# A gated cross-attention and routed-adapter block: the next batch's statistics moved behind the routing, two of four spread blocks copied by VectorE, another order of key blocks, of PSUM banks and of y's low halves

## The chip, the cores and the metric

One core of one Trainium2 chip. The metric is the device time of one execution in microseconds (us). Engines are named as the profile names them: PE is TensorE (PEld its weight loads), DVE is VectorE, ACT is ScalarE, POOL is GpSimd, SP is SyncE, which here only issues DMAs.

## What is computed

Eight batches of 256 tokens of width 512 pass through a gated cross-attention and then a gated feed-forward part whose adapters are chosen per token:

```python
q = rms_norm(layernorm(x), q_norm_w); k = rms_norm(ctx, k_norm_w); v = ctx
q, k = rope(q), rope(k)                       # 16 query heads of 32, 4 key heads
attn = softmax(causal(q @ k.T / sqrt(32)))
x = x + tanh(g_xattn) * (attn @ v) @ w_out.T
y = layernorm(x)
vecs = einsum('arh,bsh->bsar', A, y)          # 64 adapters of rank 16
routes = one_hot(top_4(norm(vecs))).sum() / 4
v = einsum('bsa,bsar->bsr', routes, vecs)
delta = einsum('bsa,ajr,bsr->bsj', routes, B, v)
x = x + tanh(g_ffn) * (y @ W.T + bias + delta)
```

## The kernel before

The program is software-pipelined over batches. In step i three batches are in work: stage A is the attention of batch i, stage F the feed-forward part of batch i-1, stage N the rotated queries and keys of batch i+1, and X stands for the load of and the statistics for batch i+2 (`statistics(n + 1)`, ten small DVE instructions behind four `bn_stats`). `run` calls the steps: -1 ("NX"), 0 ("ANX"), 1 to 5 in a hardware loop ("FANX", called middle steps below), 6 ("FAN"), 7 ("FA"), 8 ("F").

Each engine has its own program, written out by hand in `step`; engines wait for each other on counting semaphores. There is no scheduler: what stands ahead of an instruction in its engine's program runs ahead of it. Products that need float32 accuracy are split in a high and a low half (`q_hi`/`q_lo`, `yT_hi`/`yT_lo`, `v_hi`/`v_lo`, `u_hi`/`u_lo`): ACT writes the high half out of a PSUM bank, DVE then writes the low half as the bank minus the high half.

PSUM has six banks in rotation and two accumulators `acc`. `UNITS` lists every piece of TensorE work that needs a bank, in order; the place in that list modulo six is its bank (`bank_of`), and `held_before` finds the unit that had this bank last. `take` makes PE wait until that unit's bank has been read, and `READ` says which semaphore tells it. So the order of `UNITS`, apart from the order in which PE works, decides what PE waits for.

In a middle step PE does, in this order: four times four score blocks and one block of adapter vectors (`vecs`); part of `base` (y @ W); the squared norms and their transpose (`normT`), on which DVE's routing waits (`route`); score blocks transposed (`st`), the routing mask spread over the ranks (`spread`, four blocks, L519); the attention sums and values of the first 128 queries (`pv` 0 and 1); transposes of the next batch's rotated queries and keys (`qkT`); `pv` 2 and 3 (L536), which wait for POOL's causal masks (`masked`, L1130); `vsum` (L554); then from `project(0)` on without another engine's work between: two output projections (12 matmuls each), `delta_high`, `y_transposed` and `delta_low`. `tile_of` says which key block and query block the n-th `st` unit is.

DVE does in a middle step: the maxima of the scores (`maxima_of`, L869) with the rotation of the next queries between them, `rotate_keys`, `route` (L877 to L890), `choose` (L900, the vectors times the spread mask, then three sums L905 to L909), the softmax denominators and quotients, `low_keys`, `low_queries` (L959, semaphore `q_lo_ready`), `spread_v`, `residual`, `statistics` (L801 to L817), `result` (L994) and the low halves of y (L1082). ACT copies the spread blocks out of PSUM (L749) and does the exponentials (L697). POOL masks the eight diagonal blocks (L1130). SP loads `x_next` and `ctx_next` (L331, L333) for stage X.

Of the kernel before, what the change touches and what calls it, by code (L numbers as in the profile page):

```python
# [13 lines left out]
P = 128  # L14
# [32 lines left out]
def _unit_order():  # L47
    u = []
    for v in range(4):
        u += [("A", "scores", 4 * v + k) for k in range(4)] + [("F", "vecs", v)]  # L50
    u += [("A", "maxT", 0), ("F", "ssq", 0), ("F", "normT", 0)]
    u += [("A", "st", n) for n in range(4)]
    u += [("F", "maskT", 0)] + [("A", "st", n) for n in range(4, 6)]
    u += [("F", "spread", v) for v in range(4)] + [("A", "st", n) for n in range(6, 12)]
    u += [("A", "pv", 0), ("A", "pv", 1), ("N", "qkT", 0), ("N", "qkT", 1), ("N", "qkT", 2)]
    u += [("A", "pv", 2), ("A", "pv", 3), ("F", "vsum", 0)]

    u += [("A", "yT", 0), ("A", "yT", 1), ("A", "proj", 0), ("A", "proj", 1)]
    return u
# [23 lines left out]
def build(nc, a):  # L83
    ctx = ExitStack()
    with ctx:
# [99 lines left out]
        def bank(kind, n):  # L185
# [12 lines left out]
            spread_ready=4, o_hi_ready=2, v_hi_ready=1, q_hi_ready=2, k_hi_ready=1,  # L198

            yT_lo_ready=2, maxed=32, norms_taken=1, routed=1, stat_step=10, q_step=8, k_step=5, q_roped=2, k_roped=1, picked=4,  # L200
# [57 lines left out]
        def wait_all_split(eng):  # L258
# [9 lines left out]
                "spread": lambda n: ("spread_ready", n + 1),  # L268
# [10 lines left out]
        def tile_of(u):  # L279

            return (u, 0, 0) if u < KV else ((u - KV) // 2, 1 - (u - KV) % 2, 1)
# [47 lines left out]
        def _(sp):  # L329
            def load_x(n):  # L330
                sp.dma_start(x_next[:, :, :], a["x"][n].rearrange("(t p) c -> p t c", p=P)  # L331
                             ).then_inc(S["x_loaded"], 16)
                sp.dma_start(ctx_next[:, :, :], a["ctx"][n].rearrange("(t p) c -> p t c", p=P)  # L333
                             ).then_inc(S["ctx_loaded"], 16)
# [9 lines left out]
            def step(i, here, before):  # L344
# [32 lines left out]
                if "X" in here and "F" in here:  # L377
                    wait(sp, "k_roped", i + 1)
                    load_x(i + 2)
# [305 lines left out]
        def _(act):  # L685
# [4 lines left out]
            def step(i, here, before):  # L690
# [55 lines left out]
                if "F" in here:  # L746
                    for v in range(4):
                        wait(act, "spread_done", f, v + 1)
                        nc.scalar.copy(spread[:, 2 * v:2 * v + 2, :],  # L749
                                       bank("spread", v)[:, :].rearrange("p (k t) -> p k t", k=2)  # L750
                                       ).then_inc(S["spread_ready"], 1)
# [43 lines left out]
        def _(dve):  # L795
# [98 lines left out]
            def choose(f, add):  # L894
                for v in range(4):
                    wait(dve, "spread_ready", f, v + 1)
                    if v == 0:
                        wait(dve, "vecs_ready", f)
# [91 lines left out]

            def result(f, t):
# [6 lines left out]
            def step(i, here, before):  # L998
# [36 lines left out]
                if "F" in here:  # L1035
                    route(f)
                    choose(f, "A" in here)
# [36 lines left out]
                if "F" in here and "X" in here:  # L1074
                    statistics(n + 1)
                if "F" in here:
                    result(f, 0)
                if "A" in here:
                    for t in range(TILES):
                        wait(dve, "yT_hi_ready", i, t + 1)  # L1080
                        cols = slice(t * P, (t + 1) * P)
                        dve.tensor_tensor(yT_lo[:, :, cols],  # L1082
                                          bank("yT", t)[:, :].rearrange("p (c q) -> p c q", c=CHUNKS),
                                          yT_hi[:, :, cols].bitcast(F32), ALU.subtract
                                          ).then_inc(S["yT_lo_ready"], 1)
# [9 lines left out]
        def _(pool):  # L1095
            def step(i, here, before):
# [27 lines left out]
                if "A" in here:  # L1124
                    for u in range(8):
# [3 lines left out]
                        settled_wait(pool, "exp_done", i, 5 + 2 * g if t else g + 1)  # L1129
# [87 lines left out]
```

## Time and profile before

| | |
|---|---|
| median of 3 runs | 487.39 us (486.79 to 487.55) |
| the profiled execution | 487.68 us, of which the span is 485.9 us |
| PE busy | 436.7 us, 90% |
| DVE busy | 388.2 us, 80% |
| ACT, POOL busy | 153.1 us, 132.1 us |
| mean granted TensorE clock | 0.989 |

The profiled execution stands 0.29 us above the median. A middle step takes 53.0 us, and by the records PE is busy for all but 0.6 us of it; but a matmul's end is modelled, so a short wait of PE shows as a larger distance between two starts and not always as idle time. Times inside a step are read below in the middle step that begins at 237 us and ends at 290 us.

### The profile page before, as it was taken

How to read it: one execution, taken by the hardware profiler on the slowest of the kernel's cores; microseconds unless marked ns; L12 is line 12 of the kernel's file. 1: busy time of each engine (PE TensorE's matmuls, PEld its weight loads, DVE VectorE, ACT ScalarE, POOL GpSimd, SP SyncE). 2: the span in 40 equal slices, each digit the busy share in tenths (PEclk: the TensorE clock that was granted, in tenths of full speed). 3: DMA queues.
4: the chain of work that ended last, by engine and by line, in shares of the span. 5: the costliest groups of instructions: out<-in, count | busy, mean ns of one | idle time of the engine just before them, and what ended most of it. 6: DMA issues, size and time to landing. Idle time of an engine off the chain costs nothing.

```text
span 485.9 us, 8506 instructions
## 1 busy us (share of the span) xinstructions
PE 436.7 (90%) x2678; PEld 332.2 (68%) x2678; DVE 388.2 (80%) x1129; ACT 153.1 (32%) x295; POOL 132.1 (27%) x128
## 2 busy tenths in 40 slices
PE   0246877999999999999999999999999999999997
PEld 0134247856796588848896679758885799568875
DVE  5979988869896989879996989698987974596062
ACT  0453531371026401370127202550227112710320
POOL 3474653050222223051404032222205111502100
PEclk9999897999999999999999999999999999999999
DMA  6875263011521053103511152105400351000001
GB/s 208 313 163 194 98 152 81 31 57 42 141 78 55 0 132 127 40 16 81 135 43 55 38 130 91 55 0 120 136 7 1 77 141 45 2 2 37 8 1 43
DMA packets 23445, 38.59 MB, mean 79 GB/s; under 512 B 4672, under 2 KB 11968, under 8 KB 23424
## 3 DMA queue, kind: packets, MB, share of 16 engines
q1 hardware_dynamic: 21888, 33.74, 25.2%
q10 hardware_dynamic: 1152, 4.19, 2.3%
q0 software_dynamic: 384, 0.39, 0.4%
q8 instruction: 11, 0.18, 0.2%
q14 instruction: 10, 0.08, 0.1%
HBM read 18.25 MB, written 4.19 MB: 46 GB/s over the span
## 4 chain that ended last, share of the span: by engine, by line
PE 48%; issue 20%; DVE 15%; POOL 8%; ACT 6%; DMA 2%; PEldq 0%; SPq 0%; PEld 0%; POOLq 0%; DVEq 0%; ACTq 0%
PE bank L416 21%; PE acc L416 13%; PE bank L442 6%; POOL probs L1130 4%; ACT probs L697 4%; POOL r_rms L1139 3%; PE bank L536 2%; PE bank L467 2%; DVE stats L801 2%; ACT spread L749 1%; DMA vecs<-in_kw 1%; PE bank L503 1%; DVE yT_lo L1082 1%; DVE roped L841 1%; DVE x_out L994 1%
## 5 line engine op out<-in xcount | busy, mean ns | idle before, releaser
L1130 POOL TENSOR_SCALAR_AFFINE_SELECT probs<-probs 128x512 f32<-128x512 f32 x64 | 53.2, 862 | 126.0 <-ACT probs L697 125.9
L869 DVE CUSTOM_DVE_ANT_0 probs<-bank,const 128x128 f32<-128x128 f32 (+1 forms) x256 | 74.1, 351 | 9.5 <-PE bank L442 8.1
L697 ACT ACTIVATE probs<-bank 128x512 f32<-128x512 f32 x96 | 50.9, 675 | 25.3 <-PE bank L503 25.3
L721 ACT ACTIVATE probs<-bank 128x512 f32<-128x512 f32 x32 | 19.1, 598 | 109.4 <-PE bank L416 109.4
L442 PE MATMUL bank<-k_stack,q_stack 96*128 96x256 f32 x256 | 42.6, 310 | 10.4 <-PEq L438 6.7
L1139 POOL TENSOR_TENSOR r_rms<-r_rms,minus_half 128x1 f32<-128x1 f32 x16 | 21.5, 1345 | 108.4 <-DVE r_rms L983 108.4
L442 PEld LDWEIGHTS bank<-k_stack,q_stack 96*128 96x128 f32 x256 | 36.9, 210 | 15.1 <-PEq L438 7.6
L416 PE MATMUL bank<-yT_hi,w_a_hi 128*128 128x256 f32 x256 | 41.6, 285 | 0.0
L416 PE MATMUL bank<-yT_hi,w_a_lo 128*128 128x256 f32 x256 | 41.1, 283 | 0.0
L416 PE MATMUL bank<-yT_lo,w_a_hi 128*128 128x256 f32 x256 | 41.0, 283 | 0.0
L787 ACT CAST yT_hi<-bank 128x512 fp32r<-128x512 f32 x16 | 9.4, 587 | 97.0 <-PE bank L427 97.0
L503 PE MATMUL bank<-q_stack,k_stack 97*128 97x512 f32 x96 | 36.3, 470 | 3.3 <-DMA q_stack<-minus_max 2.8
L900 DVE TENSOR_TENSOR vecs<-vecs,spread 128x512 f32<-128x512 f32 x32 | 20.0, 685 | 23.4 <-ACT spread L749 23.4
L416 PEld LDWEIGHTS bank<-yT_hi,w_a_hi 128*128 128x128 f32 x256 | 35.4, 191 | 0.7 <-DVE maxima L869 0.4
L416 PEld LDWEIGHTS bank<-yT_lo,w_a_hi 128*128 128x128 f32 x256 | 35.2, 191 | 0.0
L416 PEld LDWEIGHTS bank<-yT_hi,w_a_lo 128*128 128x128 f32 x256 | 35.2, 191 | 0.0
L416 PE MATMUL acc<-w_b_hi,u_hi 128*128 128x512 f32 x128 | 34.3, 390 | 0.1
L416 PE MATMUL acc<-w_b_lo,u_hi 128*128 128x512 f32 x128 | 34.3, 389 | 0.0
L416 PE MATMUL acc<-w_b_hi,u_lo 128*128 128x512 f32 x128 | 33.3, 402 | 0.0
L1121 POOL TENSOR_TENSOR x_out<-x_res,gated_bias 128x1024 f32<-128x1024 f32 x8 | 20.4, 2548 | 36.2 <-DMA out<-x_out 19.6
L503 PEld LDWEIGHTS bank<-q_stack,k_stack 97*128 97x128 f32 x96 | 18.2, 205 | 16.0 <-ACT spread L749 8.0
L416 PEld LDWEIGHTS acc<-w_b_hi,u_hi 128*128 128x128 f32 x128 | 23.9, 188 | 5.5 <-DVE u_hi L947 0.5
(129 smaller groups left out, 837.7 us busy)
## 6 DMA issues: line engine op xcount, KB each, us to landing
q_stack<-vecs SPq DMA_DIRECT2D x96, 128.0 KB, 2.4
x_next<-in_x SPq DMA_DIRECT2D x8, 512.0 KB, 3.6
x_res<-in_x SPq DMA_DIRECT2D x8, 512.0 KB, 3.5
out<-x_out SPq DMA_DIRECT2D x16, 256.0 KB, 2.0
k_stack<-roped SPq DMA_DIRECT2D x84, 32.0 KB, 1.9
probs<-in_weights ACTq DMA_DIRECT2D x3, 512.0 KB, 8.6
ctx_next<-in_ctx SPq DMA_DIRECT2D x8, 128.0 KB, 3.4
in_yT<-in_weights ACTq DMA_DIRECT2D x2, 512.0 KB, 6.7
```

The lines of the kernel that those rows point to most:

```text
L416: ins = nc.tensor.matmul(out, l, r, start=(first and k == 0), stop=(last and k == len(terms) - 1), skip_group_check=True)
L442: ins = nc.tensor.matmul(ps[:, k * SEQ:(k + 1) * SEQ], q_stack[0:SHIFT_ROW, h, t * P:(t + 1) * P], k_stack[0:SHIFT_ROW, h // GROUP, :], st ...
L467: ins = nc.tensor.matmul(ps[q * HD:(q + 1) * HD, 0:SEQ], pick[:, parity * HD:(parity + 1) * HD], squares[:, 2 * q + parity, :], start=(par ...
L503: nc.tensor.matmul(ps[:, :], k_stack[0:SHIFT_ROW + 1, g, kb * P:(kb + 1) * P], q_stack[0:SHIFT_ROW + 1, g * GROUP:(g + 1) * GROUP, t * P:( ...
L536: ins = nc.tensor.matmul(ps[g * HD:(g + 1) * HD, :], l, pr, start=(kb == 0), stop=(kb == t), skip_group_check=True)
L697: nc.scalar.activation(to, bank("st", u)[:, :], ACT.Exp).then_inc(S["exp_done"], 1)
L721: nc.scalar.activation(squares[:, 2 * v:2 * v + 2, :], ps, ACT.Square).then_inc(S["squared"], 1)
L869: dve.tensor_tensor_reduce(slot, ps[:, k * SEQ:k * SEQ + keys], mask[:, 2 * P - keys:2 * P], 1.0, LOWEST, ALU.add, ALU.max, maxima[:, t * ...
L900: dve.tensor_tensor(part, part, spread[:, 2 * v:2 * v + 2, :], ALU.mult).then_inc(S["picked"], 1)
L1121: pool.tensor_tensor(x_out[:, :, :], x_res[:, :, :], gated_bias[:, :].unsqueeze(1).broadcast_to([P, TILES, DIM]), ALU.add).then_inc(S["bia ...
L1130: pool.affine_select(out=block_, in_=block_, compare_op=ALU.is_ge, fill=0.0, base=0, pattern=[[0, GROUP], [1, P]], channel_multiplier=-1). ...
L1139: pool.tensor_tensor(r_rms[:, t:t + 1], r_rms[:, t:t + 1], minus_half[:, 0:1], ALU.pow).then_inc(S["y_rooted"], 1)
```

## The change

Five edits, in words. (1) In `UNITS` the two projections now stand ahead of the two y transposes; the order of PE's work is the same, only the banks are exchanged. (2) DVE copies spread blocks 0 and 1 out of PSUM itself, inside `choose`; ACT copies 2 and 3. (3) `statistics(n + 1)` stands in DVE's program between `route` and `choose` in the middle steps, and SP's load of x waits for the fifth `q_step` and that of ctx for the second `k_step` of DVE in place of the end of `rotate_keys`. (4) The `st` units of the second query block do their four diagonal key blocks first, and POOL's masks wait accordingly. (5) DVE writes y's first low half ahead of `result(f, 0)` and the second one ahead of `result(f, 1)`.

```diff
@@ _unit_order
-    u += [("A", "yT", 0), ("A", "yT", 1), ("A", "proj", 0), ("A", "proj", 1)]
+    u += [("A", "proj", 0), ("A", "proj", 1), ("A", "yT", 0), ("A", "yT", 1)]
@@ build
-                "spread": lambda n: ("spread_ready", n + 1),
+                "spread": lambda n: ("spread_ready", n - 1) if n >= 2 else ("spread_taken", n + 1),
@@ tile_of
-            return (u, 0, 0) if u < KV else ((u - KV) // 2, 1 - (u - KV) % 2, 1)
+            return (u % KV, 1 if u // KV == 1 else 0, 1 if u >= KV else 0)
@@ sync
+                if wait_keys is not None:
+                    wait(sp, "k_step", wait_keys, 2)
                 sp.dma_start(ctx_next[:, :, :], a["ctx"][n].rearrange("(t p) c -> p t c", p=P)
...
                 if "X" in here and "F" in here:
-                    wait(sp, "k_roped", i + 1)
-                    load_x(i + 2)
+                    wait(sp, "q_step", i + 1, 5)
+                    load_x(i + 2, wait_keys=i + 1)
@@ scalar
-                    for v in range(4):
+                    for v in range(2, 4):
                         wait(act, "spread_done", f, v + 1)
@@ vector, choose
+                for v in range(2):
+                    wait(dve, "spread_done", f, v + 1)
+                    dve.tensor_copy(spread[:, 2 * v:2 * v + 2, :],
+                                    bank("spread", v)[:, :].rearrange("p (k t) -> p k t", k=2)
+                                    ).then_inc(S["spread_taken"], 1)
+                wait(dve, "vecs_ready", f)
                 for v in range(4):
-                    wait(dve, "spread_ready", f, v + 1)
-                    if v == 0:
-                        wait(dve, "vecs_ready", f)
+                    if v < 2:
+                        wait(dve, "spread_taken", f, v + 1)
+                    else:
+                        wait(dve, "spread_ready", f, v - 1)
@@ vector, step
                 if "F" in here:
                     route(f)
+                    if "X" in here:
+                        statistics(n + 1)
                     choose(f, "A" in here)
...
                 if "A" in here:
                     residual(i, f if "F" in here else None)
-                if "F" in here and "X" in here:
-                    statistics(n + 1)
+                if "A" in here:
+                    y_low(i, 0)
                 if "F" in here:
                     result(f, 0)
                 if "A" in here:
...
+                    y_low(i, 1)
                 if "F" in here:
                     result(f, 1)
@@ gpsimd
-                        settled_wait(pool, "exp_done", i, 5 + 2 * g if t else g + 1)
+                        settled_wait(pool, "exp_done", i, u + 1)
```

`y_low(b, t)` is the old body of the loop over `yT_lo` (wait for `yT_hi_ready`, then the bank minus `yT_hi`), made a function.

How the order of instructions moves, at three places of a middle step. A row is the line, the operation, output and inputs, and in brackets the semaphores that it waits for; line numbers of the changed kernel are two or more higher.

PE at the output projections, before; the first row is `vsum`, `w_o_hi` and `o_hi` are the first of project(0)'s operands:

```order
L554 MATMUL bank<-ssqT,const 128x256 [waits quotient_ready,vsum_ready]
L416 MATMUL bank<-w_o_hi,o_hi 128x512 [waits k_lo_ready,o_hi_ready]
L416 MATMUL bank<-w_o_hi,o_hi 128x512 x3
L416 MATMUL bank<-w_o_lo,o_hi 128x512 x4
L416 MATMUL bank<-w_o_hi,o_lo 128x512 [waits o_lo_ready]
```

and after the change:

```order
L556 MATMUL bank<-ssqT,const 128x256 [waits quotient_ready,vsum_ready]
L418 MATMUL bank<-w_o_hi,o_hi 128x512 [waits q_lo_ready,o_hi_ready]
L418 MATMUL bank<-w_o_hi,o_hi 128x512 x3
L418 MATMUL bank<-w_o_lo,o_hi 128x512 x4
L418 MATMUL bank<-w_o_hi,o_lo 128x512 [waits o_lo_ready]
```

The matmuls are the same; the first one of project(0) now waits for `q_lo_ready`, the low half of the next batch's first queries, where it waited for `k_lo_ready` (bank 0 was `qkT` 0's, bank 2 was `qkT` 2's).

DVE from the end of the routing (`chosen`) to the products of vectors and spread mask, before:

```order
L890 TENSOR_SCALAR chosen<-replaced 128x8x16 [waits route_step]
L211 ISA
L211 REGISTER_ALU [waits spread_ready]
L900 TENSOR_TENSOR vecs<-vecs,spread 128x512 [waits vecs_ready]
L211 REGISTER_ALU
L900 TENSOR_TENSOR vecs<-vecs,spread 128x512 [waits spread_ready]
L211 REGISTER_ALU
L900 TENSOR_TENSOR vecs<-vecs,spread 128x512 [waits spread_ready] x2
L905 TENSOR_TENSOR vecs<-vecs 128x1024 [waits picked]
```

and after the change (the rows left out are the rest of the statistics, and register instructions):

```order
L892 TENSOR_SCALAR chosen<-replaced 128x8x16 [waits route_step]
L211 ISA
L803 BN_STATS stats<-x_next 128x6 [waits x_loaded]
L803 BN_STATS stats<-x_next 128x6
...
L899 CAST spread<-bank 128x512 [waits spread_done]
L211 REGISTER_ALU
L899 CAST spread<-bank 128x512 [waits spread_done]
...
L909 TENSOR_TENSOR vecs<-vecs,spread 128x512 [waits spread_taken]
L211 REGISTER_ALU
L909 TENSOR_TENSOR vecs<-vecs,spread 128x512 [waits spread_taken]
L909 TENSOR_TENSOR vecs<-vecs,spread 128x512 [waits spread_ready] x2
```

The statistics and two copies (CAST) out of PSUM now stand ahead of the first product.

PE at the loop's boundary, from the last `delta_low` to the next step's first scores, before:

```order
L416 MATMUL acc<-w_b_hi,u_lo 128x512 x8
...
L442 MATMUL bank<-k_stack,q_stack 128x256 [waits yT_lo_ready,stacked0]
L442 MATMUL bank<-k_stack,q_stack 128x256
L442 MATMUL bank<-k_stack,q_stack 128x256 [waits yT_lo_ready]
L442 MATMUL bank<-k_stack,q_stack 128x256
L442 MATMUL bank<-k_stack,q_stack 128x256 [waits x1_ready]
```

and after the change:

```order
L418 MATMUL acc<-w_b_hi,u_lo 128x512 x8
...
L444 MATMUL bank<-k_stack,q_stack 128x256 [waits x1_ready,stacked0]
L444 MATMUL bank<-k_stack,q_stack 128x256
L444 MATMUL bank<-k_stack,q_stack 128x256 [waits x1_ready]
L444 MATMUL bank<-k_stack,q_stack 128x256
L444 MATMUL bank<-k_stack,q_stack 128x256 [waits yT_lo_ready]
L444 MATMUL bank<-k_stack,q_stack 128x256
L444 MATMUL bank<-k_stack,q_stack 128x256 [waits yT_lo_ready]
```

The first two score blocks of a step no longer wait for y's low halves, but for `x1_ready`; the third and the fourth wait for them now.

## Rows read from the trace of the kernel before

**Rows 1.** The page: span, then TensorE's busy time, share and instructions.

```profile
span 485.9 us, 8506 instructions
...
PE 436.7 (90%) x2678; PEld 332.2 (68%) x2678; DVE 388.2 (80%) x1129; ACT 153.1 (32%) x295; POOL 132.1 (27%) x128
```

**Rows 2.** Windows over one step of the middle loop: busy us (instructions) per engine.

```profile
237.68:290.67 52.99, 52.38 (x333) 40.29 (x334) 46.69 (x140) 17.37 (x35) 13.21 (x12) 1.00 0.26 72
```

**Rows 3.** The chain that ended last, at the loop's boundary: start us, us, what.

```profile
289.94 0.69 DVE yT_lo L1082
...
290.67 0.98 PE bank L442 x6
```

**Rows 4.** Timeline, PE, boundary of two middle steps: start us, us, instructions.

```profile
287.57 2.09 PE L416 MATMUL acc<-w_b_hi,u_lo 128*128 128x512 f32 x8
290.07 1.58 PE L442 MATMUL bank<-k_stack,q_stack 96*128 96x256 f32 x8 [0.41 <-DVE yT_lo L1082]
291.49 0.64 PE L416 MATMUL bank<-yT_hi,w_a_hi 128*128 128x256 f32 x4
```

**Rows 5.** Timeline, PE, boundary of steps 6 and 7, without statistics between.

```profile
393.64 2.10 PE L416 MATMUL acc<-w_b_hi,u_lo 128*128 128x512 f32 x8
...
396.54 0.64 PE L416 MATMUL bank<-yT_hi,w_a_hi 128*128 128x256 f32 x4
```

**Rows 6.** Timeline, DVE, maxima of a middle step: the first and the sixteenth.

```profile
238.20 0.28 DVE L869 CUSTOM_DVE_ANT_0 probs<-bank,const 128x128 f32<-128x128 f32 x1
...
245.63 0.41 DVE L869 CUSTOM_DVE_ANT_0 probs<-bank,const 128x256 f32<-128x256 f32 x1
```

**Rows 7.** Timeline, DVE, from the routing to the first sum.

```profile
257.35 0.29 DVE L877 COPY norms<-bank 128x128 f32<-128x128 f32 x1 [0.67 <-PE bank L477]
...
262.21 2.50 DVE L900 TENSOR_TENSOR vecs<-vecs,spread 128x512 f32<-128x512 f32 x4 [3.04 <-ACT spread L749]
264.74 1.54 DVE L905 TENSOR_TENSOR vecs<-vecs 128x1024 f32<-128x1024 f32 x1
```

**Rows 8.** Timeline, DVE, low halves of the queries, and the step's end.

```profile
273.77 1.28 DVE L959 TENSOR_TENSOR vecs<-bank,vecs 128x512 fp32r<-128x512 f32 x2
...
286.13 1.28 DVE L801 BATCH_NORM_STATS2 stats<-x_next 128x6 f32<-128x512 f32 x2
...
288.67 0.75 DVE L994 SCALAR_TENSOR_TENSOR x_out<-acc,gates,x_out 128x512 f32<-128x512 f32 x1
```

**Rows 9.** Timeline, PE, middle and late part of the same step.

```profile
261.63 2.48 PE L503 MATMUL bank<-q_stack,k_stack 97*128 97x512 f32 x6
...
268.08 1.92 PE L536 MATMUL bank<-probs,ones 128*32 128x512 f32 x16
...
271.65 0.70 PE L554 MATMUL bank<-ssqT,const 128*128 128x256 f32 x2
272.00 1.27 PE L416 MATMUL bank<-w_o_hi,o_hi 128*128 128x512 f32 x4
```

**Rows 10.** Timeline, ACT, middle of the same step.

```profile
261.43 2.12 ACT L749 CAST spread<-bank 128x512 bf16<-128x512 f32 x4
```

**Rows 11.** Timeline, POOL, the last three masks of the step.

```profile
264.19 3.62 POOL L1130 TENSOR_SCALAR_AFFINE_SELECT probs<-probs 128x512 f32<-128x512 f32 x3 [2.17 <-ACT probs L697]
```

**Rows 12.** Timeline, SP's queue, loads in the middle of the step.

```profile
254.37 1.17 SPq L368 DMA_DIRECT2D q_stack<-minus_max  x2
256.88 0.38 SPq L331 DMA_DIRECT2D x_next<-in_x  x1
```

**Rows 13.** The page's DMA issues: KB each, median us to landing.

```profile
x_next<-in_x SPq DMA_DIRECT2D x8, 512.0 KB, 3.6
```

**Rows 14.** Timeline, PE, a wait in the first attention step.

```profile
57.42 0.69 PE L565 MATMUL bank<-const,k_rope 128*128 128x128 f32 x2 [2.33 <-DVE k_rope L856]
```

**Rows 15.** Windows of 1 us around it: PE, PEld, DVE, ACT, POOL busy, PEclk.

```profile
57.00:58.00 1.00, 0.58 (x2) 0.29 (x2) 1.00 (x2) 0.00 (x0) 0.00 (x0) 0.50 0.00 0
...
60.00:61.00 1.00, 1.00 (x12) 0.18 (x8) 0.96 (x3) 0.08 (x1) 1.00 (x1) 0.79 1.09 268
```

More of the change, by code:

```diff
@@ L197, in build @@
             yT_hi_ready=2, vecs_ready=4, squared=4, ssqT_ready=1, minus_ready=1, exp_done=12, chosenT_ready=1,
-            spread_ready=4, o_hi_ready=2, v_hi_ready=1, q_hi_ready=2, k_hi_ready=1,
-            yT_lo_ready=2, maxed=32, norms_taken=1, routed=1, stat_step=10, q_step=8, k_step=5, q_roped=2, k_roped=1, picked=4,
+            spread_ready=2, o_hi_ready=2, v_hi_ready=1, q_hi_ready=2, k_hi_ready=1,
+            yT_lo_ready=2, spread_taken=2, maxed=32, norms_taken=1, routed=1, stat_step=10, q_step=8, k_step=5, q_roped=2, k_roped=1, picked=4,
             vsum_ready=1, sums_taken=2, norm_step=4, quotient_ready=2, o_lo_ready=2, v_lo_ready=1, u_hi_ready=2, q_lo_ready=2, k_lo_ready=1,
@@ L329, in _, with load_x @@
         def _(sp):
-            def load_x(n):
+            def load_x(n, wait_keys=None):
                 sp.dma_start(x_next[:, :, :], a["x"][n].rearrange("(t p) c -> p t c", p=P)
                              ).then_inc(S["x_loaded"], 16)
+                if wait_keys is not None:
+                    wait(sp, "k_step", wait_keys, 2)
                 sp.dma_start(ctx_next[:, :, :], a["ctx"][n].rearrange("(t p) c -> p t c", p=P)
@@ L989, in residual, with y_low @@
                                       ALU.subtract, ALU.mult).then_inc(S["y_ready"], 1)
+            def y_low(b, t):
+                wait(dve, "yT_hi_ready", b, t + 1)
+                cols = slice(t * P, (t + 1) * P)
+                dve.tensor_tensor(yT_lo[:, :, cols], bank("yT", t)[:, :].rearrange("p (c q) -> p c q", c=CHUNKS),
+                                  yT_hi[:, :, cols].bitcast(F32), ALU.subtract).then_inc(S["yT_lo_ready"], 1)
             def result(f, t):
@@ L1078, in step @@
                 if "A" in here:
[L1079 to L1085, printed above, removed]
+                    y_low(i, 1)
                 if "F" in here:
```

## The prediction

> **What bounds the kernel now.** I read the page first: PE is busy for 436.7 of 485.9 us [rows 1]. The windows cut at the steps' boundaries then show that a middle step lasts 52.99 us with PE busy for 52.38 [rows 2]. There are five of them, then "FAN", "FA" and "F". The chain that ended last runs through PE, and at the loop's boundary it enters PE from DVE: y's low half ends and the scores go on 0.04 us later [rows 3]. The reader is to look at starts in the timeline, not at idle time. From the start of the last eight products to the first adapter product PE takes 291.49 - 287.57 = 3.92 us at this boundary [rows 4], but 396.54 - 393.64 = 2.90 us at the boundary of steps 6 and 7, where DVE has no statistics to do [rows 5]. So 1.02 us of each middle step is a wait that the statistics cause.
>
> From `project(0)` (272.00) on PE has work of its own up to that boundary, and the row ahead of it, `vsum`, starts at 271.65 [rows 9]: PE does not wait there. DVE is the engine that is next to bind. It is late in its own program: it begins `low_queries` at 273.77 [rows 8], 1.8 us after PE began `project(0)`. Nobody on PE minds yet, because those banks go to the y transposes much later.
>
> **The change part by part.** I follow one cycle of a middle step, from `project(0)` to the next `project(0)`, now 53.0 us.
>
> *Step's end.* The statistics leave it: DVE is there from 286.13 to 288.67, 2.54 us [rows 8]. y's low halves come ahead of each result, and the first two score blocks wait for `x1_ready`, long given. PE then takes 2.90 us in place of 3.92: -1.02 us. Not all of it stays. DVE starts its maxima at 238.20 and ends unit 7 at about 246.0, 7.8 us later [rows 6], and PE wants that unit's bank some 7.6 us after its first adapter product; with PE 1.0 us earlier and DVE only as much earlier as `result` allows, a wait of about 0.1 us is added. Sum: -0.9 us. I count this once for each of the boundaries behind steps 1 to 5. The one behind step 6 already takes 2.90 us, and at the one ahead of step 1 I take nothing.
>
> *After the routing.* DVE waits there for 3.04 us for ACT's first spread copy [rows 7]. The statistics' 2.54 us go into that gap: DVE is done with them at about 259.2 + 2.5 = 261.7, against 262.21 for its first product. If x is there: SP can issue its load right behind the two shift DMAs, at 254.37 + 1.17 = 255.6 in place of 256.88 [rows 12], and it lands 3.6 us later [rows 13], at 259.2. That is just in time; up to 0.3 us of wait is in the range.
>
> Then two copies of 128x512 out of PSUM. DVE's copy of a quarter of the width took 0.29 us [rows 7], a lower bound; two `low_queries` of the same width out of PSUM took 1.28 us together [rows 8], 0.60 from start to start, the nearest row. I take 1.2 us for both, between 0.6 and 1.3. The Trainium skill, page "VectorE: DVE Perf Modes", section "The TRN2 errata — SBUF-src ops pay a fixed extra latency per instruction", has 120 cycles plus one per column at 0.96 GHz for a PSUM source, which is 0.66 us a copy; by it the first product would come 0.1 us later and the sum would be 0.6 us higher. The rows do not show this copy, so that stays open.
>
> The first product starts at 261.75 + 1.2 = 262.95, 0.74 us later than before. Against that, POOL's last masks overlap the sums behind the products today: three masks fill 264.19 to 267.81 [rows 11], and the first sum takes 1.54 us for 1024 columns, where four products of 512 columns took 2.50 us with POOL idle [rows 7], 1.25 us for as many columns. With the diagonals first the last masks come 2 us earlier and leave the sums. I credit 0.3 us of at most 0.9. DVE's chain is 0.44 us later: the first `low_queries` ends at 273.77 + 0.64 + 0.44 = 274.85.
>
> *ACT and PE in the middle.* ACT gives up two of the four copies that take it 2.12 us [rows 10], so its exponentials start 0.9 us earlier; and `pv` 2, at 268.08 now [rows 9], waited for the mask of the last-but-one exponential. It comes about 1.0 us earlier, and `vsum` ends at about 271.0.
>
> *The bank exchange.* Here the loss lies. `project(0)` now writes the bank of `qkT` 0, and waits until `low_queries(n, 0)` has read it. PE is ready at 271.0 and may go on at 274.85 + 0.1 = 274.95: it idles for 3.9 us, and `project(0)` starts 2.95 us later than today's 272.00. Behind it stands everything that PE has to do to the step's end, and there it has no slack to give back: DVE's `residual` needs the projections, the y transposes need `residual`. What PE gained in the middle, 1.0 us, is swallowed by this wait. `project(1)`'s bank is read 0.6 us after `project(0)`'s, no further wait. Per cycle: +2.95 - 0.9 = +2.05 us.
>
> *TensorE's clock.* In the first attention step PE stood still for 2.33 us ahead of a transpose [rows 14]. The windows of 1 us then have the granted clock at 0.50, the lower of the two levels (1.2 GHz), from 57 us on, and 0.79 at 60 to 61 us [rows 15]: 3.4 us at half speed, which is 1.7 us of work lost. The new wait is 3.9 us long, in each of six steps, ahead of PE's densest stretch. I take the clock to fall each time and to cost 1.7 us each time, between 0 and 2.5. The Trainium skill, page "TensorE: Matmul & The Clock Gate", section "HAM oscillation — how this bites in real kernels", tells of a kernel whose matmuls wait for data between groups and which starts every group at half rate; by it all six waits cost, and without it the sum below would lack 10.2 us. The trace has one such wait in steady work only at the start, so it bears it out once.
>
> *Sum against the profiled 487.68 us.* Step 1: +2.95. Steps 2 to 5: 4 x 2.05 = +8.2. Step 6 has no statistics, so its copies start as soon as the blocks are there, 0.5 us earlier: 2.95 - 0.5 - 0.9 = +1.55. Step 7 has no stage N, so its project(0) does not wait for queries, and the 1.0 us of the middle shows, less 0.1: -0.9. Step 8: products wait for DVE's two copies (1.2 us) in place of the first of ACT's (0.5): +0.6. Together +12.4. Clock: 6 x 1.7 = +10.2. 487.7 + 22.6 = 510.3 us. That execution stood 0.3 us above the median, so against the median it is 510.0; I say 510.3.
>
> The other edits cost nothing: the loads of x have the same bytes, and the masks lie on POOL, idle for most of the step. If the cover of the x load went (it lands 1 us late, say), DVE's chain and with it `project(0)` would be later by as much, +5 us in five steps.
>
> **The rivals.**
>
> *The wait without the clock.* PE waits, but the clock holds, or falls only here and there: 500.1 us. For it: only one wait of this kind is on record, and it came out of a sparse stretch, whereas PE is busy without a break ahead of `vsum`. Against: 3.9 us is well over 2.33.
>
> *The wait is hidden (faster).* If DVE reached the end of `low_queries(n, 0)` by 271.0, when PE has done `vsum`, the exchange would cost nothing; then five boundaries give 5 x 0.9 and seven middles 7 x 1.0, less 0.6: 476.8 us. It decides at 3.9 us: that is how much DVE's chain would have to be shorter than I work it out. It cannot be, since DVE is already at 273.77 when it starts that instruction, in a run in which nothing was put ahead of it [rows 8]. A smaller form: a gain survives only if `project(0)` starts less than 0.9 us later than now.
>
> *DVE's chain is longer than reckoned.* x late by 1 us, copies at 0.7 us, products slowed by the two masks that now fall on them: +1.5 us in each cycle, and a wait that long leaves the clock low for longer. 510.3 + 8 = 518.
>
> *The change does nothing.* The gains (0.9 a boundary) would have to equal the wait: no row gives that.
>
> **How the numbers follow.** Wait and lower clock: 0.68, 510.3 us. Wait with the clock held: 0.18, 500.1. Longer chain: 0.08, 518. Hidden: 0.04, 476.8; nothing: 0.02. The range runs from the held clock with a chain 0.3 us shorter in six steps (500.1 - 1.8 = 498.3) to the longer chain: 498 to 519. What a measurement of this kernel can tell from no change is 0.2%, 1.0 us. Slower 0.94, within 0.02, faster 0.04.
>
> **What would show it.** Right: in a middle step the row ahead of `project(0)` on PE is a wait of 3 to 4.5 us released by DVE's `low_queries`; the step lasts about 56.7 us (55.0 if the clock holds); windows of 1 us behind the wait have a PEclk of 0.50 for some 3 us; the boundary takes 2.9 us; DVE's first product starts about 5.6 us after its copy of the norms (4.86 now); DVE's statistics do not wait for a DMA. Wrong: a wait under 1 us at `project(0)`, a step under 53 us, a second wait at `st` or `pv`, or the clock at 1.00 throughout.

## The result and the profile after

The changed kernel takes 513.0 us (median of 4 runs, 508.6 to 513.38) where the kernel before takes 487.38 us on the same chip (486.79 to 487.55): 1.0507 times as long, 95% interval 1.0449 to 1.0565. The profiled execution took 512.79 us, 25.1 us more than the one before. The page, span, PE's busy share, its slices and the granted clock in tenths:

```profile
span 511.1 us, 8506 instructions
...
PE 442.3 (87%) x2678; PEld 335.8 (66%) x2678; DVE 401.2 (78%) x1145; ACT 146.9 (29%) x279; POOL 122.8 (24%) x128
...
PE   0256769988999799979999799979999799999987
...
PEclk9999898989999899999999899998999799999999
```

PE is busy for 5.6 us more than in [rows 1], though it has the same instructions, and its slices now have a 7 once per step. Windows over two middle steps (busy us of PE, PEld, DVE, ACT, POOL; then the granted clock, the DMA share and GB/s):

```profile
191.29:247.22 55.93, 51.79 (x334) 39.98 (x333) 48.62 (x141) 16.68 (x33) 11.82 (x12) 1.00 0.25 68
247.22:304.80 57.58, 53.45 (x335) 41.16 (x334) 48.67 (x141) 16.69 (x33) 11.81 (x12) 0.97 0.25 67
```

There are two kinds of step: 55.93 us at full clock, and 57.58 us where the clock fell; the one before took 52.99 [rows 2]. In the first, PE's busy time has fallen from 52.38 to 51.79 us, and its idle time has gone from 0.6 to 4.1 us. PE's timeline of that step's middle and end (start us, us, instructions, and in brackets the idle time before them with its releaser):

```profile
217.31 1.56 PE L505 MATMUL bank<-q_stack,k_stack 97*128 97x512 f32 x4 [0.94 <-DVE spread L899]
...
226.18 0.70 PE L556 MATMUL bank<-ssqT,const 128*128 128x256 f32 x2
229.82 1.17 PE L418 MATMUL bank<-w_o_hi,o_hi 128*128 128x512 f32 x4 [2.95 <-ACT o_hi L703]
...
245.28 2.10 PE L418 MATMUL acc<-w_b_hi,u_lo 128*128 128x512 f32 x8
247.22 1.11 PE L444 MATMUL bank<-k_stack,q_stack 96*128 96x256 f32 x8
248.17 0.64 PE L418 MATMUL bank<-yT_hi,w_a_hi 128*128 128x256 f32 x4
```

Two things to see. `project(0)` comes 3.64 us behind `vsum`, where 0.35 us lay between them [rows 9]; and the boundary now takes 248.17 - 245.28 = 2.89 us instead of 3.92 [rows 4]. PE also waits 0.94 us ahead of the ninth `st` block, which it did not before: that bank is a spread block's, which DVE now reads. `vsum` starts 226.18 - 211.40 = 14.78 us after DVE's copy of the norms, where it was 271.65 - 257.35 = 14.30 us [rows 7] [rows 9]. The same stretch on DVE:

```profile
211.40 0.29 DVE L879 COPY norms<-bank 128x128 f32<-128x128 f32 x1 [0.65 <-PE bank L479]
...
213.37 1.29 DVE L803 BATCH_NORM_STATS2 stats<-x_next 128x6 f32<-128x512 f32 x2
...
215.56 0.52 DVE L815 TENSOR_SCALAR rms<-aggr 128x2 f32<-128x2 f32 x1
...
216.58 1.28 DVE L899 CAST spread<-bank 128x512 bf16<-128x512 f32 x2
217.78 3.08 DVE L909 TENSOR_TENSOR vecs<-vecs,spread 128x512 f32<-128x512 f32 x4
220.90 1.23 DVE L914 TENSOR_TENSOR vecs<-vecs 128x1024 f32<-128x1024 f32 x1
...
229.00 1.28 DVE L968 TENSOR_TENSOR vecs<-bank,vecs 128x512 fp32r<-128x512 f32 x2
```

The first product starts 6.38 us after the copy of the norms, where it was 4.86 us [rows 7], and `low_queries` starts at 229.00. POOL's masks lie beside the statistics and the products:

```profile
213.06 3.58 POOL L1141 TENSOR_SCALAR_AFFINE_SELECT probs<-probs 128x512 f32<-128x512 f32 x6 [15.81 <-ACT probs L699]
217.44 1.67 POOL L1141 TENSOR_SCALAR_AFFINE_SELECT probs<-probs 128x512 f32<-128x512 f32 x2 [0.80 <-ACT probs L699]
```

Windows of 1 us behind one step's `project(0)`, which starts at 172.25, and behind the next one's at 229.82 (the clock is the last figure but two):

```profile
173.00:174.00 1.00, 1.00 (x5) 0.79 (x4) 1.00 (x2) 0.00 (x0) 0.00 (x0) 0.73 0.15 33
174.00:175.00 1.00, 1.00 (x4) 0.81 (x3) 1.00 (x2) 0.00 (x0) 0.00 (x0) 0.50 0.98 213
...
176.00:177.00 1.00, 1.00 (x4) 0.77 (x3) 0.29 (x1) 0.00 (x0) 0.00 (x0) 0.56 0.16 42
...
230.00:231.00 1.00, 1.00 (x5) 0.82 (x5) 1.00 (x3) 0.00 (x0) 0.00 (x0) 1.00 0.00 0
```

In the first the clock goes to 0.50 (1.2 GHz) for 3.4 us in the middle of dense work, 1.2 us after the wait is over; in the second, behind a wait of the same length, it stays at 1.00. The six waits of steps 1 to 6 last, from start to start, 2.31 us (step 1), 3.64 or 3.65 us (steps 2 to 5) and 3.91 us (step 6). Around the first the clock held, around three of the next four it fell, and at the last it was low for twice as long (398.8 to 405.6 us). It also fell once in step 1, from 105.2 to 108.6 us, where PE's delay only shortened the wait that followed.

### The profile page after: what moved, and what is told of

Same layout as the page of the kernel before. It is cut to its first block, busy times and chain, and to the rows that moved or that the text cites. A ratio compares the mean times of both kernels' runs of the same rounds, so it can differ in the third digit from the quotient of the medians.

```text
span 511.1 us, 8506 instructions
## 1 busy us (share of the span) xinstructions
PE 442.3 (87%) x2678; PEld 335.8 (66%) x2678; DVE 401.2 (78%) x1145; ACT 146.9 (29%) x279; POOL 122.8 (24%) x128
## 4 chain that ended last, share of the span: by engine, by line
PE 53%; DVE 28%; issue 7%; DMA 5%; ACT 2%; SPq 2%; POOL 1%; DVEq 1%; PEldq 0%; PEld 0%
PE bank L418 24%; PE acc L418 20%; DVE vecs L909 4%; PE bank L444 4%; DMA x_next<-in_x 3%; DVE probs L871 2%; DVE scratch L928 2%; DVE scratch L941 2%; DVE scratch L933 1%; DVE vecs L914 1%; PE bank L429 1%; DVE spread L899 1%; DVE stats L803 1%; DVE o_lo L946 1%; DVE scratch L835 1%
## 5 line engine op out<-in xcount | busy, mean ns | idle before, releaser
L1141 POOL TENSOR_SCALAR_AFFINE_SELECT probs<-probs 128x512 f32<-128x512 f32 x64 | 44.2, 724 | 117.4 <-ACT probs L699 117.3
L699 ACT ACTIVATE probs<-bank 128x512 f32<-128x512 f32 x96 | 51.2, 617 | 25.3 <-PE bank L505 25.1
L444 PE MATMUL bank<-k_stack,q_stack 96*128 96x256 f32 x256 | 40.8, 307 | 6.9 <-PEq L440 6.7
L505 PE MATMUL bank<-q_stack,k_stack 97*128 97x512 f32 x96 | 33.1, 450 | 8.7 <-DVE spread L899 4.8
L1132 POOL TENSOR_TENSOR x_out<-x_res,gated_bias 128x1024 f32<-128x1024 f32 x8 | 20.5, 2559 | 63.5 <-DMA out<-x_out 36.0
L418 PE MATMUL bank<-w_o_hi,o_hi 128*128 128x512 f32 x64 | 20.3, 441 | 17.1 <-ACT o_hi L703 17.1
L418 PEld LDWEIGHTS bank<-w_o_hi,o_hi 128*128 128x128 f32 x64 | 12.6, 210 | 23.7 <-ACT o_hi L703 20.5
```

What stands on the lines that cost most here:

```text
L418: ins = nc.tensor.matmul(out, l, r, start=(first and k == 0), stop=(last and k == len(terms) - 1), skip_group_check=True)
L444: ins = nc.tensor.matmul(ps[:, k * SEQ:(k + 1) * SEQ], q_stack[0:SHIFT_ROW, h, t * P:(t + 1) * P], k_stack[0:SHIFT_ROW, h // GROUP, :], st ...
L505: nc.tensor.matmul(ps[:, :], k_stack[0:SHIFT_ROW + 1, g, kb * P:(kb + 1) * P], q_stack[0:SHIFT_ROW + 1, g * GROUP:(g + 1) * GROUP, t * P:( ...
L699: nc.scalar.activation(to, bank("st", u)[:, :], ACT.Exp).then_inc(S["exp_done"], 1)
L1132: pool.tensor_tensor(x_out[:, :, :], x_res[:, :, :], gated_bias[:, :].unsqueeze(1).broadcast_to([P, TILES, DIM]), ALU.add).then_inc(S["bia ...
L1141: pool.affine_select(out=block_, in_=block_, compare_op=ALU.is_ge, fill=0.0, base=0, pattern=[[0, GROUP], [1, P]], channel_multiplier=-1). ...
```

## The experiments

Two theories were on trial. **The exchange**: nearly all the loss is the wait at `project(0)` for DVE's `low_queries`, and TensorE's clock that falls in it. **The rival**: the loss is DVE's longer program behind the routing (statistics and copies ahead of the products), and PE would be late with the banks in either order. "Before" is always the unchanged kernel, run beside it on the same chip. Waits at `project(0)` are given from the start of `vsum` to the start of `project(0)`, 0.35 us where PE does not wait.

**e1: the old banks, all else as changed.**

```diff
-    u += [("A", "proj", 0), ("A", "proj", 1), ("A", "yT", 0), ("A", "yT", 1)]
+    u += [("A", "yT", 0), ("A", "yT", 1), ("A", "proj", 0), ("A", "proj", 1)]
```

> The changed kernel with one edit undone: the order of the units, so the projections have their old banks again and do not wait for the low half of the next queries; statistics, copies, key blocks and y's low halves stay as changed. Theory A (the bank exchange is the loss): PE goes from vsum into the first projection with no gap, the boundary of two steps keeps its 2.9 us, a middle step takes about 52.6 us, and the kernel 484 us (481 to 487), below the kernel before. Theory B (DVE's longer chain is what costs, whatever the banks): the wait turns up at another place (the low half of the first projection, or u_hi), a middle step stays at 55 us or more, 500 us or more.

489.59 us against 487.73, ratio 1.0036 (1.0014 to 1.0057). The one line of `UNITS` is worth 513.0 - 489.6 = 23.4 of 25.6 us, so the exchange theory holds; but I had expected 484 (481 to 487), and the rest is no gain. Its PE rows:

```profile
265.02 1.56 PE L505 MATMUL bank<-q_stack,k_stack 97*128 97x512 f32 x4 [0.94 <-DVE spread L899]
...
277.50 1.19 PE L418 MATMUL bank<-w_o_hi,o_hi 128*128 128x512 f32 x4 [0.16 <-ACT o_hi L703]
```

The boundary is at 2.89 us, but a step takes 53.36 us: PE loses that 1.0 us again, and 0.3 more, in three places. From the boundary's first adapter product to the norms it takes 0.4 us longer than before, from the norms to `vsum` 0.5 (14.77 us in place of 14.30, with 0.94 us of idle time for DVE's copies ahead of `st` inside), and from `project(0)` to the last `delta_low` 0.5, most of it ahead of `project(1)`, which waits for the attention output of a late DVE.

**e2: the new banks alone**, in the kernel before (the inverse of the line above).

> The kernel before with the order of the units alone changed. Theory A: the first low half of the queries ends at 274.4 on the clock of the old trace, so the first projection starts 2.5 us later than 272.0, the boundary gains only 0.4 us, a middle step takes about 55.1 us at the full clock; with the clock falling in some of the waits 502 us (498 to 508). Theory B (the exchange is harmless by itself, because DVE's chain is shorter here): within 1 us of the kernel before.

500.11 us (median of three runs, 499.18 to 501.41), ratio 1.0238 (1.0209 to 1.0267); a fourth run took 507.2 us, with a mean granted clock of 0.973 where the three had 0.983 to 0.986. PE, from `vsum` to `project(0)`, and the boundary:

```profile
223.06 0.70 PE L554 MATMUL bank<-ssqT,const 128*128 128x256 f32 x2
226.05 1.15 PE L416 MATMUL bank<-w_o_hi,o_hi 128*128 128x512 f32 x4 [2.28 <-ACT o_hi L701]
...
241.47 2.10 PE L416 MATMUL acc<-w_b_hi,u_lo 128*128 128x512 f32 x8
...
244.36 0.64 PE L416 MATMUL bank<-yT_hi,w_a_hi 128*128 128x256 f32 x4
```

The exchange alone makes the wait: 2.99 us from start to start. The boundary surprised me: 2.89 us where I had expected a gain of 0.4 us only, with the statistics still at the step's end. As I read it, a PE that is held up at `project(0)` gives DVE time to do them unseen; so the boundary's 1.0 us is no separate gain of the moved statistics in this kernel. A step at full clock takes 54.73 us, 1.7 more than before; the clock fell around two of the six waits.

**e3: the changed kernel with work for PE in the wait:** twelve matmuls whose result nobody uses (so too in e9).

```diff
+                    if F and N:
+                        wait(pe, "k_lo_ready", n)
+                        for r in range(12):
+                            nc.tensor.matmul(bank("yT", 0)[:, :], w_hi["o"][:, 0, 0:P], w_hi["o"][:, 1, :],
+                                             start=True, stop=True, skip_group_check=True)
                     project(0)
```

> The changed kernel with twelve matmuls of 128x512 (2.7 us) put on PE in the wait ahead of the first projection of steps 1 to 6, on the free bank of the first y transpose, out of constant weights; their result is used by nobody. Theory A (the clock falls because of the wait and costs about 1.6 us each time it does): no window behind a wait at 0.50, every middle step at 56.0 us, the kernel at 504 us (502 to 506). Rival C (the lower clock hides behind DVE's chain and costs nothing, or the fillers delay the projection): 512 us or more.

505.01 us, ratio 1.0349 (1.0321 to 1.0377). PE at the wait, and one window behind it:

```profile
223.98 0.70 PE L556 MATMUL bank<-ssqT,const 128*128 128x256 f32 x2
224.33 3.11 PE L666 MATMUL bank<-w_o_hi 128*128 128x512 f32 x12
227.63 1.17 PE L418 MATMUL bank<-w_o_hi,o_hi 128*128 128x512 f32 x4 [0.19 <-ACT o_hi L708]
```

```profile
229.00:230.00 1.00, 1.00 (x6) 0.80 (x5) 1.00 (x2) 0.00 (x0) 0.00 (x0) 1.00 0.68 147
```

`project(0)` comes no earlier, the clock is 1.00 behind every wait, every middle step takes 55.9 us, and the kernel is 513.0 - 505.0 = 8.0 us faster. Of the two profiled executions, 0.5 us of that difference arises ahead of the first filled wait (`project(0)` of step 0 at 62.59 and 62.11 us), where the fillers have no part. The other 7.5 us are the clock's share of the loss behind the waits, and the fillers changed only what PE does in them.

**e4: the changed kernel with all four copies on ACT again.**

```diff
-                    for v in range(2, 4):
+                    for v in range(4):
                         wait(act, "spread_done", f, v + 1)
...
-                for v in range(2):
-                    wait(dve, "spread_done", f, v + 1)
-                    dve.tensor_copy(spread[:, 2 * v:2 * v + 2, :],
```

> The changed kernel with the copies undone: ACT copies all four spread blocks, DVE none; banks, statistics, key blocks and y's low halves as changed. Theory A: the chain on DVE from the norms to the low queries is 1.2 us shorter, so the wait of PE is, and each of the six cycles: 506 us or less, down to 500 where the clock falls less often. Rival D (DVE then waits for ACT's last copies for as long): 511 us or more.

503.5 us, ratio 1.032 (1.029 to 1.0349). A step at full clock takes 54.84 us, 1.1 less than in the changed kernel; `project(0)` waits 3.24 us from start to start in the middle steps (3.39 in step 1, 3.01 in step 6), and the clock fell around three of the six waits. Theory A's figure of 506 us or less holds, Rival D's does not.

**e5: e1 and e4 together:** old banks, ACT copies; the statistics, the key blocks and y's low halves as changed.

> Two edits undone: the old order of the units and all four spread copies on ACT. Left of the change: the statistics behind the routing, the diagonal key blocks first, y's low half ahead of the result. Theory A (with the old banks, what ate the 1.0 us won at the boundary is the 1.2 us of copies that stand in DVE's chain and ahead of PE's score blocks 8 and 9): boundary 2.9 us, no wait at the second projection, a middle step 51.9 to 52.3 us, the kernel 482 to 484 us, faster than the kernel before. Rival E (the statistics themselves, slowed by POOL's masks, ate it): 487 us or more.

483.66 us (482.61 to 483.92) against 488.18, ratio 0.9912 (0.9898 to 0.9926): faster than both kernels. PE, and DVE behind the routing:

```profile
268.42 0.70 PE L556 MATMUL bank<-ssqT,const 128*128 128x256 f32 x2
268.77 1.28 PE L418 MATMUL bank<-w_o_hi,o_hi 128*128 128x512 f32 x4
```

```profile
256.47 1.29 DVE L803 BATCH_NORM_STATS2 stats<-x_next 128x6 f32<-128x512 f32 x2 [0.35 <-DMA x_next<-in_x]
...
259.49 2.92 DVE L901 TENSOR_TENSOR vecs<-vecs,spread 128x512 f32<-128x512 f32 x4
```

No wait at `project(0)`, a boundary of 2.89 us, a step of 52.30 us. DVE's first product starts 5.19 us after the norms (254.30), 0.33 later than before: the statistics fill the gap in which DVE waited for the spread blocks, and little more. With e1 this prices the two copies on DVE: 53.36 - 52.30 = 1.06 us a step.

**e6: e5 with the key blocks and POOL's masks in the old order.**

```diff
-            return (u % KV, 1 if u // KV == 1 else 0, 1 if u >= KV else 0)
+            return (u, 0, 0) if u < KV else ((u - KV) // 2, 1 - (u - KV) % 2, 1)
...
-                        settled_wait(pool, "exp_done", i, u + 1)
+                        settled_wait(pool, "exp_done", i, 5 + 2 * g if t else g + 1)
```

> As the previous run, and the order of key blocks and masks undone as well, so that only the statistics behind the routing and y's low half ahead of the result are left. Theory A': the masks fall on DVE's small statistics and on the products when the diagonals come first, and on the sums when they do not; the sum over products and sums differs by under 0.4 us, and PE's wait for the last mask returns: a middle step 0.3 to 0.6 us longer than in the previous run, 485 to 486 us. Rival: the key blocks' order is worth nothing here, within 0.5 us of the previous run.

484.27 us, ratio 0.992 (0.9905 to 0.9934). The order of the key blocks is worth 0.6 us in all and 0.2 us a step (52.49 against 52.30). I had expected 485 to 486 us and 0.3 to 0.6 us a step, so the rival, worth nothing within 0.5 us, is nearly what came.

**e7: the changed kernel with the statistics back at the step's end.**

```diff
                     route(f)
-                    if "X" in here:
-                        statistics(n + 1)
...
                     residual(i, f if "F" in here else None)
+                if "F" in here and "X" in here:
+                    statistics(n + 1)
                 if "A" in here:
                     y_low(i, 0)
```

> The changed kernel with the statistics back at the end of the step; banks, copies, key blocks and y's low halves as changed. Theory A: DVE's chain from the norms to the low queries loses what the statistics put into it, 1.2 to 1.3 us, and the boundary takes about 3.7 us again, 0.8 more; a middle step 55.4 us in place of 55.9 at the full clock, the kernel 505 to 511 us. Rival E (the statistics fill a gap and cost nothing there): the chain stays as long and the kernel takes 515 us or more.

513.05 us, ratio 1.0506 (1.0482 to 1.053): the same time as the changed kernel, and between the two theories. It is the same by accident, as e9 shows. PE, DVE, and windows of 1 us:

```profile
225.99 0.70 PE L556 MATMUL bank<-ssqT,const 128*128 128x256 f32 x2
229.92 2.05 PE L418 MATMUL bank<-w_o_hi,o_hi 128*128 128x512 f32 x4 [3.23 <-ACT o_hi L703]
```

```profile
216.38 1.29 DVE L899 CAST spread<-bank 128x512 bf16<-128x512 f32 x2 [2.08 <-PE bank L521]
217.59 3.37 DVE L909 TENSOR_TENSOR vecs<-vecs,spread 128x512 f32<-128x512 f32 x4
```

```profile
230.00:231.00 1.00, 1.00 (x3) 0.81 (x4) 1.00 (x3) 0.00 (x0) 0.00 (x0) 0.50 0.00 0
...
235.00:236.00 1.00, 1.00 (x3) 0.75 (x3) 0.58 (x1) 0.00 (x0) 0.00 (x0) 0.50 0.58 132
```

DVE's copies now wait 2.08 us for PE: alone behind the routing they lie in DVE's gap and cost nearly nothing (the product starts 5.12 us after the norms), and PE is earlier at `vsum`. But the wait grows to 3.93 us from start to start, and the clock falls around all six waits, around three of them for 6.8 us: 30.7 us at the lower level around waits, against 17.1 in the changed kernel (20.5 with the fall in step 1).

**e8: the changed kernel with `low_queries` ahead of the first queries' quotient.** Banks and work are unchanged.

```diff
                     low_keys(n)
+                    low_queries(n, 0)
+                    low_queries(n, 1)
...
                     quotient(i, 1)
-                if "N" in here and "F" in here:
-                    low_queries(n, 0)
-                    low_queries(n, 1)
```

> The changed kernel with one more edit: DVE does both low halves of the queries right behind the low half of the keys, ahead of the second half of the softmax work, 3.4 us earlier. Theory A (PE waits for this very instruction): the wait ahead of the first projection goes to under 0.5 us; o_lo and the second o_hi come 1.2 us later, so waits of about 1 and 0.6 us appear inside the projections; a middle step about 54.3 us, the clock holds, 494 us (491 to 498). Rival F (the wait is for the high half of the attention output, as the profile's releaser has it): the wait stays, or grows by 1.2 us, 513 us or more.

496.02 us, ratio 1.0163 (1.0143 to 1.0183). PE:

```profile
221.16 0.70 PE L556 MATMUL bank<-ssqT,const 128*128 128x256 f32 x2
221.74 1.17 PE L418 MATMUL bank<-w_o_hi,o_hi 128*128 128x512 f32 x4
...
224.48 1.20 PE L418 MATMUL bank<-w_o_hi,o_lo 128*128 128x512 f32 x4 [0.65 <-DVE o_lo L946]
225.95 1.20 PE L418 MATMUL bank<-w_o_hi,o_hi 128*128 128x512 f32 x4 [0.28 <-ACT o_hi L703]
```

The wait is gone (0.58 us from start to start) and with it the lower clock, by an edit that moves only when DVE reads the `qkT` banks. So the releaser is `low_queries`, as predicted, though the profile's rows name ACT's `o_hi`. ACT's rows of the changed kernel tell why:

```profile
225.73 0.62 ACT L703 CAST o_hi<-scratch 128x512 fp32r<-128x512 f32 x1 [1.26 <-DVE scratch L941]
...
229.11 0.62 ACT L703 CAST o_hi<-scratch 128x512 fp32r<-128x512 f32 x1 [1.83 <-DVE scratch L941]
```

The `o_hi` that ends just ahead of `project(0)` (229.82) is the second half's; `project(0)` reads the first, done at 226.35. The first of the two `low_queries`, which start at 229.00, ends at the same moment as that second `o_hi`. What the queries' low halves gain, the attention outputs lose: PE waits 0.93 us for them in a step of 54.40 us.

**e9: e7 with e3's matmuls in the wait.**

> The kernel of e7 (statistics back at the step's end, the rest as changed) with the twelve filler matmuls of e3 in PE's wait. Theory A (e7 has shorter steps than the changed kernel at the full clock, and the lower clock, 30.7 us of it in e7's trace against 20.5 us, made the two times equal): no low clock behind a wait, a middle step of 54.8 us, the kernel 498 to 500 us, 5 us or more below the changed kernel with the same fillers (505.0). Rival G (the statistics' place is worth nothing and the clock has no part in it): 503 to 507 us.

500.18 us, ratio 1.0244 (1.0225 to 1.0264), 0.2 above the range of theory A. Against e7 12.9 us come back, and every middle step takes 54.9 us: this is what e7 hid. At full clock the statistics cost 505.0 - 500.2 = 4.8 us in the changed kernel (I had said 5 or more), about 1.0 us a step.

**e10: e5 with the statistics back:** of the five edits the key blocks with their masks and y's low halves are left.

> Three edits undone: the order of the units, the copies and the statistics' place. Left of the change: the diagonal key blocks first and y's low half ahead of the result. Theory A (with the old banks DVE is late at the boundary, so the statistics' 2.5 us there are paid by PE): the boundary takes 3.7 to 4.0 us again in place of 2.9, a middle step 52.9 to 53.3 us, the kernel 486.5 to 488 us, 3 to 4 us above e5. Rival: the y low order alone brings the boundary to 2.9 us, 484 us.

487.82 us, ratio 1.0001 (0.9992 to 1.001). PE at the boundary:

```profile
291.21 0.98 PE L444 MATMUL bank<-k_stack,q_stack 96*128 96x256 f32 x6 [0.75 <-DVE yT_lo L995]
292.03 0.64 PE L418 MATMUL bank<-yT_hi,w_a_hi 128*128 128x256 f32 x4
```

From the last `delta_low` (287.93) to the adapters it is 4.10 us, a little above [rows 4] and above my 3.7 to 4.0: y's low halves ahead of the result gain nothing while the statistics stand ahead of them. e5's whole gain of 4.2 us hangs on the moved statistics, 0.75 us a step. Whether the statistics would bring it without y's new order as well, no run shows.

**All runs in one table.** The step is a middle one at full clock, from `project(0)` to `project(0)`; where two lengths stand, the second has a fall of the clock in it.

| kernel | banks | statistics | two copies | us | step |
|---|---|---|---|---|---|
| before | old | at the end | ACT | 487.4 | 53.0 |
| e10 | old | at the end | ACT | 487.8 | 53.0 |
| e5 | old | behind routing | ACT | 483.7 | 52.3 |
| e6 (old key blocks) | old | behind routing | ACT | 484.3 | 52.5 |
| e1 | old | behind routing | DVE | 489.6 | 53.4 |
| e8 (`low_queries` first) | new | behind routing | DVE | 496.0 | 54.4 |
| e2 | new | at the end | ACT | 500.1 | 54.7 |
| e9 (filled) | new | at the end | DVE | 500.2 | 54.9 |
| e7 | new | at the end | DVE | 513.1 | none without a fall; 56.3 to 57.9 |
| e4 | new | behind routing | ACT | 503.5 | 54.8 |
| e3 (filled) | new | behind routing | DVE | 505.0 | 55.9 |
| changed | new | behind routing | DVE | 513.0 | 55.9, 57.6 |

## Why the prediction was right, and where it was not

The measured 513.0 us lies in the range, 2.7 us above the predicted 510.3. The main steps are shown: the exchange makes the wait, and the clock falls with it. Two terms were mis-sized in opposite ways, and that the total came so near is in part luck.

*The exchange makes PE wait for `low_queries`:* right, shown by e1 and e2 from both sides and by e8 for the releaser. Two of the named signs did not come as named. The row of the wait reads 2.95 us, just under the 3 to 4.5 (3.64 from start to start), and it names `o_hi`. And a second wait, at `st`, which I had listed as a sign of being wrong, is there, 0.94 us long.

*The boundary at 2.90 us:* right in size (2.89 us at every boundary). The cause I gave it, the moved statistics, holds only with the old banks (e5 against e10); with the new ones it comes by itself (e2, e7).

*DVE's chain:* this is the step that failed in size. From the norms to `project(0)` I had 14.65 + 2.95 = 17.60 us; the trace has 229.82 - 211.40 = 18.42. The statistics should have been done 4.40 us after the norms and were done 5.18 us after. They began 0.12 us behind my figure, since x landed at 213.34, and they took 3.21 us where they took 2.54. POOL's masks now lie beside them; L815 took 0.52 us, and in e7, away from the masks, 0.17:

```profile
245.57 0.17 DVE L815 TENSOR_SCALAR rms<-aggr 128x2 f32<-128x2 f32 x1
```

So the first product came 6.38 us after the norms, where I had 5.6. The statistics did wait for x, by a tenth of a microsecond here and by 0.35 us in e5, so the other sign, that they do not wait for a DMA, failed narrowly. The two copies took 1.20 us from the first one's start to the first product, as I took from the nearest row. The Trainium skill, page "VectorE: DVE Perf Modes", section "The TRN2 errata — SBUF-src ops pay a fixed extra latency per instruction", gives, as an estimate from its formula, 0.66 us for one such copy. The trace agrees for the length of one (1.28 us for both, less the 0.60 between two starts, is 0.68), but the second starts 0.60 us after the first, and the chain goes by that. The masks' credit of 0.3 us was right net: products 0.6 us longer, sums 0.9 us shorter. That DVE's gap of 3.04 us cannot hold both the statistics and the copies, I had reckoned with, at 0.74 us for the first product; it came 1.52 us later. e4 and e9 show the same from the other side: each alone leaves the step at 54.8 or 54.9 us, both make it 55.9.

*The middle's gain of 1.0 us on PE:* did not come; `vsum` is 0.5 us later after the norms. I had ACT's two copies fewer start the exponentials earlier, and had not asked who frees the spread banks for the last `st` blocks: DVE now does, behind the statistics, and PE waits 0.94 us for it. In the changed kernel the wait at `project(0)` swallows this, which is why that wait is shorter than the 3.9 us I had although DVE is later; in e1 it is part of the loss.

*The sum at full clock:* 12.4 us predicted. The cycle was to grow by 2.05 us and grew by 2.9: 3.77 from the norms to `project(0)`, less 1.03 at the boundary, and 0.2 in the rest. Step 1 gave +3.5, steps 2 to 5 together +11.6 where I had 8.2, step 6 +2.0, step 7 -0.5 (its clock held in e3, 51.07 us against 51.55), the end +1.1: 17.7 us in all.

*The clock:* the mechanism was right, the size was not. I had six falls at 1.7 us each, 10.2 us. The fall in each of three waits cost 1.6 us (57.57 less 55.94 between two `project(0)`), the long one at the last wait 2.7 us (53.73 less e3's 51.07), and two waits had none: 7.5 us. 17.7 + 7.5 = 25.2 us is the difference of the two spans. So a term 5.3 us too small stood against one 2.7 us too large. The Trainium skill, page "TensorE: Matmul & The Clock Gate", section "HAM oscillation — how this bites in real kernels", describes a kernel in which every group behind such a wait starts at half rate. Here the clock was low when `project(0)` began at one wait of six, it fell 0.3 to 1.2 us later at three, and at two it held.

*The rivals:* the wait with the clock held was priced at 500.1; e3 is that case and takes 505.0, the difference being mostly DVE's chain. The longer chain is true in part: +0.8 us a cycle in place of +1.5. The hidden wait would have needed DVE 3.9 us earlier, and no run came near it with this order of DVE's work. e8 hid the wait by another order, and at 496.0 us it is still slower than before, far from the 476.8 of that rival: the waits for the attention output come in its place.

## What to carry to other kernels

A list of banks in rotation is a list of waits: before two entries are exchanged, look up for each who had the bank last and when that reader is done, not only who uses it next. A gap on an engine is a budget that can be spent once: two edits that each fit into it are to be summed. And where a wait on PE precedes dense work, its price is the wait plus what the clock takes; a few matmuls of no use in the wait tell the two apart.

## What the runs showed of the hardware

The granted clock did not fall at each wait of one length. In the profiled executions, with waits from start to start: at 2.94 to 2.99 us (e2) it fell around two of six, at 3.01 to 3.39 us (e4) around three, in the changed kernel around none of one at 2.31, three of four at 3.65 and one at 3.91, and at 3.91 to 3.99 us (e7) around all six. It never did where the gap was filled (e3, e9) or under 0.9 us (e8). The fall began up to 1.2 us before the wait's end (step 6 of the changed kernel) or up to 1.5 us after it (e2); one lasts 3.4 us, some last 6.8. Why one wait has it and the next of the same length has not, no run settled. The counts differ from one execution to the next as well: the changed kernel's four runs had mean clocks of 0.970, three times, and 0.982, the one that took 508.6 us; e2's had 0.973 to 0.986, e4's 0.976 to 0.983, e7's 0.960 to 0.967.

DVE and POOL slow each other down. Four products with POOL idle took 2.50 us [rows 7], beside two masks 3.08; the three sums took 3.27 us beside masks and 2.33 without; a `tensor_scalar` of two elements took 0.52 us in place of 0.17. Three masks beside the sums took 3.62 us [rows 11], 1.2 us each, where the five before them, with DVE idle for most of the time, took 0.6 each, and six beside the statistics of the changed kernel 0.6 each too (3.58):

```profile
259.02 3.00 POOL L1130 TENSOR_SCALAR_AFFINE_SELECT probs<-probs 128x512 f32<-128x512 f32 x5 [15.81 <-ACT probs L697]
```

In e7 the two copies out of PSUM lay beside masks and took 1.29 us, no more than the 1.28 of the changed kernel, where masks lay beside them for under half of that time. The Trainium skill, page "SBUF — State Buffer", section "Who interferes with whom", has a DVE instruction with two SBUF inputs contend with a reading GpSimd one; products and sums agree with it.
